# Moving the quantising of the feed-forward weights into the first attention iterations

## The edit

The quantising block is dropped. A class holds its steps, and the attention's engines call them in their own `step`, for batch 0 at one stage or another: `first(n6)` is true in iteration -6, `first(n5)` in -5, `first(n4)` in -4 and `first(n3)` in -3. The raw weights lie in parts of `x2T_all` that are not in use yet, and in `w_down`. One bank, the cross outputs' `outX`, takes the place of the two banks, so that each turned half waits for the low half of the one before. The constants are loaded by the attention block, and the feed-forward weights after them and after the first batch's rows.

```diff
         with ExitStack() as scope:
             constants = AttentionConstants(scope, nc, a, x2T_all)
-            quantise_weights(nc, a, ident, wT, w_down, constants)
-            attention(nc, a, ident, x2T_all, xmax_all, x2_dram, stacks_dram, constants)
+            weights = WeightQuantiser(scope, nc, a, ident, x2T_all, wT, w_down)
+            attention(nc, a, ident, x2T_all, xmax_all, x2_dram, stacks_dram, constants, weights)
...
+class WeightQuantiser:
+    ORDER = ("w_up", "w_down", "w_gate")
+    TURNED = ("w_up", "w_gate")
...
+    def scales(self, dve, n):
...
+        dve.tensor_reduce(self.scale[n][:], self.raw[n], AX.X, ALU.max, apply_absolute_value=True)
...
+        dve.tensor_scalar(self.scale[n][:], self.scale[n][:], 1.0 / WMAX, TINY, ALU.mult, ALU.max)
...
+        dve.reciprocal(self.inverse[n][:], self.scale[n][:]).then_inc(self.step_done, 1)
+    def integers(self, dve, n):
+        e = self.ORDER.index(n)
+        dve.wait_ge(self.step_done, 4 * e + 3)
+        wait(dve, self.value_done, e)
+        dve.tensor_tensor(self.quant, self.raw[n], self.spread(self.inverse[n]), ALU.mult).then_inc(self.step_done, 1)
+    def values(self, dve, n):
...
+        dve.tensor_tensor(self.raw[n], self.quant, self.spread(self.scale[n]), ALU.mult).then_inc(self.value_done, 1)
+    def turn(self, pe, bank, f):
+        n, k, h = self.TURNED[f // self.N_FILLS], (f // 2) % KT, f % 2
+        pe.wait_ge(self.value_done, self.ORDER.index(n) + 1)
+        wait(pe, self.lo_done, f)
...
+            ins = pe.transpose(bank[:, j * P:(j + 1) * P], ...)      # 3 of them
+    def high(self, act, bank, f):
+        act.wait_ge(self.turned, f + 1)
+        act.activation(self.part(0, f), bank[:, 0:self.HALF], ACT.Copy).then_inc(self.hi_done, 1)
+    def low(self, dve, bank, f):
+        dve.wait_ge(self.hi_done, f + 1)
+        dve.tensor_tensor(self.part(1, f), bank[:, 0:self.HALF], self.part(0, f).bitcast(F32), ALU.subtract)
...
 SP:   at its start                      + weights.load_ident(sp); constants.load_weights(sp, constants.names)
       after load_x(n6)                  + if first(n6): weights.load(sp)
 ACT:  at its start                      + constants.load_columns(act); constants.load_rows(act)
       after even_self(n4, 1)            + if first(n3): high 4
       after copy_xT(n6)                 + if first(n3): high 5;  if first(n4): high 2
       after hi_keys_self(n6)            + if first(n3): high 6
       after exp_self(n5, 1)             + if first(n3): high 7;  if first(n4): high 3
       after hi_queries_self(n6)         + if first(n5): high 0
       after copy_probs(n5, 1)           + if first(n5): high 1
 DVE:  after pick_self(n4, 1)            + if first(n3): low 4
       after residual(n4, 0)             + if first(n3): low 5;  if first(n4): low 2
       after max_self(n5, 1)             + if first(n3): low 6
       after lo_with_bias(n6, "Ks")      + if first(n3): low 7;  if first(n4): low 3
       after reciprocal_self(n5, 0)      + if first(n4): integers("w_gate")
       after lo_with_bias(n6, "Qs")      + if first(n5): low 0; integers("w_down"); low 1; values("w_down"); scales("w_gate")
                                         + if first(n6): scales("w_up"); integers("w_up"); values("w_up"); scales("w_down")
       after values_with_bias(n4, 2)     + if first(n4): values("w_gate")
 PE:   after self_values(n4, 1)          + if first(n3): turn 4
       after transpose_x(n6)             + if first(n3): turn 5;  if first(n4): turn 2
       after self_scores(n5, 1)          + if first(n3): turn 6;  if first(n4): turn 3
       after values_cross(n4, 0)         + if first(n3): turn 7
       after project_T(n6, "Qs")         + if first(n5): turn 0
       after transpose_probs(n5, 1)      + if first(n5): turn 1
       cross_values(n, 0) of batch 0     + wait for all eight low halves
```

More of the change, by code:

```diff
@@ L232, in load_rows @@
         eng.dma_start(self.alibi_r, self.a["alibi_r"]).then_inc(self.const_ld, 16)
-def quantise_weights(nc, a, ident, wT, w_down, constants):
+class WeightQuantiser:
+    ORDER = ("w_up", "w_down", "w_gate")
+    TURNED = ("w_up", "w_gate")
     NB = KT * F // QBLK
[L238 to L324, removed]
@@ L327, in attention, with __init__, blocks @@
-def attention(nc, a, ident, x2T_all, xmax_all, x2_dram, stacks_dram, constants):
+    HALF = F // 2
+    N_FILLS = 2 * KT
+    def __init__(self, ctx, nc, a, ident, x2T_all, wT, w_down):
+        self.a, self.ident, self.wT, self.w_down = a, ident, wT, w_down
+        n = KT * F
+        after_weights, after_alibi = 2 * KT * D, (L + H * L) // 2
+        def blocks(ap):
+            return ap.rearrange("p (b e) -> p b e", e=QBLK)
+        self.raw = {"w_gate": blocks(x2T_all[:, 0, after_weights:after_weights + n]),
+                    "w_up": blocks(x2T_all[:, 1, after_alibi:after_alibi + n]),
+                    "w_down": w_down[:].rearrange("p t (b e) -> p (t b) e", e=QBLK)}
+        self.quant = blocks(x2T_all[:, 1, after_alibi + n:after_alibi + n + n // 2].bitcast(I16))
+        self.scale = {n: ctx.enter_context(nc.sbuf_tensor(f"scale_{n}", [P, self.NB], F32)) for n in self.ORDER}
+        self.inverse = {n: ctx.enter_context(nc.sbuf_tensor(f"inverse_{n}", [P, self.NB], F32)) for n in self.ORDER}
+        self.loaded = {n: ctx.enter_context(nc.semaphore(f"loaded_{n}")) for n in self.ORDER}
+        self.ident_ld, self.step_done, self.value_done, self.turned, self.hi_done, self.lo_done = (
+            ctx.enter_context(nc.semaphore(n))
+            for n in ("ident_ld", "w_step_done", "w_value_done", "w_turned", "w_hi_done", "w_lo_done"))
@@ new lines, in load_ident, with load, spread @@
+    def load_ident(self, sp):
+        sp.dma_start(self.ident[:], self.a["ident"]).then_inc(self.ident_ld, 16)
+    def load(self, sp):
+        for n in self.ORDER:
+            sp.dma_start(self.raw[n].rearrange("p (t b) e -> p t (b e)", t=self.a[n].shape[0] // P),
+                         self.a[n].rearrange("(t p) i -> p t i", p=P)).then_inc(self.loaded[n], 16)
+    def spread(self, ap):
+        return ap[:].rearrange("p (b o) -> p b o", o=1).broadcast_to([P, self.NB, QBLK])
+    def scales(self, dve, n):
+        e = self.ORDER.index(n)
+        dve.wait_ge(self.loaded[n], 16)
+        dve.tensor_reduce(self.scale[n][:], self.raw[n], AX.X, ALU.max, apply_absolute_value=True)\
+            .then_inc(self.step_done, 1)
+        dve.wait_ge(self.step_done, 4 * e + 1)
+        dve.tensor_scalar(self.scale[n][:], self.scale[n][:], 1.0 / WMAX, TINY, ALU.mult, ALU.max)\
+            .then_inc(self.step_done, 1)
+        dve.wait_ge(self.step_done, 4 * e + 2)
+        dve.reciprocal(self.inverse[n][:], self.scale[n][:]).then_inc(self.step_done, 1)
@@ new lines, in integers @@
+    def integers(self, dve, n):
+        e = self.ORDER.index(n)
+        dve.wait_ge(self.step_done, 4 * e + 3)
+        wait(dve, self.value_done, e)
+        dve.tensor_tensor(self.quant, self.raw[n], self.spread(self.inverse[n]), ALU.mult).then_inc(self.step_done, 1)
+    def values(self, dve, n):
+        e = self.ORDER.index(n)
+        dve.wait_ge(self.step_done, 4 * e + 4)
+        dve.tensor_tensor(self.raw[n], self.quant, self.spread(self.scale[n]), ALU.mult).then_inc(self.value_done, 1)
@@ new lines, in part @@
+    def part(self, p, f):
+        n, k, h = self.TURNED[f // self.N_FILLS], (f // 2) % KT, f % 2
+        return self.wT[n][p][:, k, h * self.HALF:(h + 1) * self.HALF]
+    def turn(self, pe, bank, f):
+        n, k, h = self.TURNED[f // self.N_FILLS], (f // 2) % KT, f % 2
+        pe.wait_ge(self.value_done, self.ORDER.index(n) + 1)
+        wait(pe, self.lo_done, f)
+        rows = self.raw[n].rearrange("p (t b) e -> p t (b e)", t=FT)
+        for j in range(FT // 2):
+            ins = pe.transpose(bank[:, j * P:(j + 1) * P], rows[:, h * (FT // 2) + j, k * P:(k + 1) * P], self.ident[:])
+        ins.then_inc(self.turned, 1)
@@ L328, in attention @@
+    def high(self, act, bank, f):
[3 more added lines that the diff above has]
+        dve.wait_ge(self.hi_done, f + 1)
+        dve.tensor_tensor(self.part(1, f), bank[:, 0:self.HALF], self.part(0, f).bitcast(F32), ALU.subtract)\
+            .then_inc(self.lo_done, 1)
+def attention(nc, a, ident, x2T_all, xmax_all, x2_dram, stacks_dram, constants, weights):
     with ExitStack() as ctx:
@@ L443, in wait_drain, with first @@
                 eng.wait_ge(drained[bank], n.fills(use) + 1)
+        turn_bank = outX[:].rearrange("p k l -> p (k l)")
+        def first(n):
+            return n is not None and not n.looped and n.off == 0
         block = ctx.enter_context(nc.Block())
@@ L448, in _ @@
         def _(sp):
+            weights.load_ident(sp)
+            constants.load_weights(sp, constants.names)
             def load_x(n):
@@ L535, in step @@
                     load_x(n6)
+                if first(n6):
+                    weights.load(sp)
                 if n3:
@@ L645, in _ @@
         def _(act):
```

(66 more changed lines are left out.)

## The computation

```python
def lpbq_dequant(w):                       # what the change moves
    O, I = w.shape
    wb = w.reshape(O, I // 32, 32)
    s = jnp.maximum(jnp.max(jnp.abs(wb), axis=-1, keepdims=True) / 7.0, 1e-12)
    return (jnp.clip(jnp.round(wb / s), -8.0, 7.0) * s).reshape(O, I)

def ffn(x, w_gate, w_up, w_down):          # w_gate, w_up: (768, 256); w_down: (256, 768)
    x = act_qdq(x)
    up = act_qdq(x @ lpbq_dequant(w_up).T)
    gate = act_qdq(x @ lpbq_dequant(w_gate).T)
    gate = act_qdq(gate * fixed_qdq_u16(jax.nn.sigmoid(gate)))
    return act_qdq(gate * up) @ lpbq_dequant(w_down).T

x = layernorm(x + self_attention(x))       # x: (32, 112, 256), 16 heads of 16
x = layernorm(x + cross_attention(x, ctx)) # ctx: (32, 375, 256); softmax over the queries
x = layernorm(x + ffn(x, w_gate, w_up, w_down))
```

## Where the time went without the edit

| | |
|---|---|
| time, median of 3 runs | 1104.57 us (1101.99 to 1105.56) |
| the profiled execution, its time | 1103.74 us |
| its span | 1101.9 us |
| PE busy | 1004.1 us (91%) |
| DVE busy | 892.7 us (81%) |
| ACT busy | 891.0 us (81%) |
| POOL busy | 533.8 us (48%) |

### Its profile

How to read it: one execution, slowest core, us unless ns; L and a number is a source line. 1 busy time by engine, 2 the same in 40 slices (tenths; PEclk the granted TensorE clock), 3 DMA queues, 4 the chain that set the end, 5 groups by cost and what they waited for, 6 DMA issues and landing times. The chain is left out here.

```text
span 1101.9 us, 28772 instructions
## 1 busy us (share of the span) xinstructions
PE 1004.1 (91%) x7910; PEld 854.6 (78%) x7910; DVE 892.7 (81%) x1983; ACT 891.0 (81%) x3030; POOL 533.8 (48%) x588
## 2 busy tenths in 40 slices
PE   1468999999999999999999999999779989797997
PEld 0357888888888888888888888877469978686897
DVE  7346888888888888888888888888645689899698
ACT  1367999999999999999999999997526699553894
POOL 0123456555565565546554655564400067677243
PEclk9989999999999999999999999999779999999799
DMA  6127766677677766776667667764300000000233
GB/s 180 50 75 207 201 185 192 191 203 193 175 201 194 196 179 191 197 192 188 186 193 204 187 181 198 204 185 121 86 9 0 1 1 1 1 0 1 65 106 96
DMA packets 138145, 149.15 MB, mean 135 GB/s; under 512 B 17282, under 2 KB 137826, under 8 KB 138088
## 3 DMA queue, kind: packets, MB, share of 16 engines
q1 hardware_dynamic: 136128, 148.04, 47.9%
q10 hardware_dynamic: 1960, 0.42, 0.3%
HBM read 94.47 MB, written 53.94 MB: 135 GB/s over the span
## 5 line engine op out<-in xcount | busy, mean ns | idle before, releaser
L668 ACT ACTIVATE Ps<-score,nmax_s 112x112 f32<-112x112 f32 x512 | 174.8, 399 | 10.7 <-DVE nmax_s L862 10.7
L576 POOL TENSOR_TENSOR Ph<-Px 125x448 f32<-125x448 f32 x128 | 146.4, 1144 | 72.0 <-ACT Px L687 69.5
L679 ACT ACTIVATE Px<-score,nmax_h 125x112 f32<-125x112 f32 x512 | 172.6, 369 | 0.7 <-DVE nmax_h L855 0.3
L593 POOL TENSOR_TENSOR Vn<-Vx,rZc 125x128 f32<-125x128 f32 x192 | 77.0, 402 | 188.3 <-DVE x L951 85.8
L855 DVE TENSOR_REDUCE nmax_c<-score 125x8 fp32r<-125x896 f32 x128 | 138.9, 1085 | 20.3 <-PE score L1139 19.3
L583 POOL TENSOR_TENSOR Ps<-Ps,rZs 112x896 f32<-112x896 f32 x64 | 107.7, 1683 | 83.2 <-DVE rZs L900 42.1
L687 ACT ACTIVATE Px<-score 125x896 f32<-125x896 f32 x128 | 119.7, 935 | 17.7 <-PE score L1150 9.8
L1139 PE MATMUL score<-QxS,KxS 96*125 96x224 f32 x768 | 128.1, 290 | 3.8 <-DMA QxS<-Qx_parts 2.3
L668 ACT ACTIVATION_READ_ACCUMULATOR Ps<-score,nmax_s 112x1 f32 x512 | 129.5, 253 | 0.0
L1139 PEld LDWEIGHTS score<-QxS,KxS 96*125 96x125 f32 x768 | 103.2, 191 | 22.0 <-issue 11.1
L679 ACT ACTIVATION_READ_ACCUMULATOR Px<-score,nmax_h 125x1 f32 x512 | 114.3, 223 | 0.0
(11 more groups left out here) (229 smaller groups left out, 3051.1 us busy)
## 6 DMA issues: line engine op xcount, KB each, us to landing
KxS<-Kx_parts SPq DMA_DIRECT2D x192, 187.5 KB, 3.4
Kx_parts<-Kx SPq DMA_DIRECT2D x64, 375.0 KB, 3.9
ctx_in<-in_ctx SPq DMA_DIRECT2D x32, 375.0 KB
KsS<-Ks_parts SPq DMA_DIRECT2D x192, 56.0 KB, 2.2
QsS<-Qs_parts SPq DMA_DIRECT2D x96, 112.0 KB, 3.0
QxS<-Qx_parts SPq DMA_DIRECT2D x192, 56.0 KB, 3.5
Ks_parts<-Ks SPq DMA_DIRECT2D x32, 224.0 KB, 1.9
Qs_parts<-Qs SPq DMA_DIRECT2D x32, 224.0 KB, 3.1
```

The source lines that it names most:

```text
L576: pool.tensor_tensor(Ph[p][:], Px[u % NPX][:, :, 0:L // 2], Px[u % NPX][:, :, L // 2:L], ALU.add)\
L593: pool.tensor_tensor(Vn[u % NPX][:], Vx[n.par][:, c, P * t:P * (t + 1)].rearrange("s (h e) -> s h e", h=OCT), rZc[u % NPX][:].rearrange("s ...
L668: ins = act.activation(Ps[:, g, :], score[slot][0:L, h // QUAD, (h % QUAD) * L:(h % QUAD + 1) * L], ACT.Exp, bias=nmax_s[:, g:g + 1], accu ...
L679: ins = act.activation(Px[u % NPX][:, h, :], score[SLOT_OF[f"C{u}"]][0:C, h // QUAD, (h % QUAD) * L:(h % QUAD + 1) * L], ACT.Exp, bias=max ...
```

## A guess before measuring

The prediction took the kernel to be bound by latency where the change acts, not by an engine. Its terms, -20 + 1.7 + 2.5 + 4, gave about -12 us: 1092.5 us, range 1085.5 to 1098.

## Timing with the edit

The edit hardly moved the run time (-0.39%).

The changed kernel takes 1100.81 us (median of 7 runs, 1098.58 to 1101.9), the kernel before 1105.21 us (7 runs). The ratio is 0.9961 (95% interval 0.9947 to 0.9975): 4.4 us faster, where 12 us were forecast. Its profiled execution took 1100.81 us, with a span of 1099.0 us.

The account below looks back on a forecast made before the run.

Parts of the forecast that it names:

- attention starts earlier: Start of kernel: attention, waiting behind the quantising block, starts at about 12.5 us instead of 32.66, 20 us removed.
- given back in iteration -5: Iteration -5: 7.1 us of inserted VectorE work meets 5.38 us of idle time, costing about 1.7 us.
- in iteration -4: Iteration -4: VectorE stalls some 2.5 us at a low half whose high half ScalarE makes after its second eight exponentials.
- in iteration -3: Iteration -3: the same low-half stall, in the busier iteration that pays for four fills, counted at 4 us.
- bytes over the rate of the busy windows: Start: 2.5 MB left at the first two windows' rate take about 10.5 us, plus 2 us for the biases' small transfers.
- Iteration -6: Iteration -6: the moved VectorE passes, 8.3 us, fit the idle time of 8.51 us.
- The other side: Eight fills: PE, ScalarE and VectorE lock for 2.6 us each, 21 us return, 1105.5 us; chance of within 0.3% 0.05.

## Looking back

### Why the prediction was wrong

The forecast was 1092.5 us, 12 us faster; measured were 4.4 us. The sign and the form of the sum were right (a large piece off the front, part of it given back in the first iterations of the attention, nothing later). Three of its four terms were too kind. They are read from the traces as the lead, which is how much earlier the first self maximum of a batch starts than in the kernel before: 15.9 us at batch 0 (iteration -5), 12.3 at batch 1, 6.4 at batch 2, 2.8 at batch 3, and about 3 from there to the end.

| term | forecast | in the traces | what it was |
|---|---|---|---|
| attention starts earlier | 20 | 15.9 | last constants at 15.6 us, not 12.5; a table load of 1.28 us now on the path |
| given back in iteration -5 | 1.7 | 3.55 | overrun of DVE 1.3, and matmuls at the low clock 2.2 |
| in iteration -4 | 2.5 | 5.9 | low half 3: 3.0; behind it 2.9, from the fills 4 and 5, the clock, and DVE and POOL side by side |
| in iteration -3 | 4 | 3.6 | low halves 6 and 7 and turn 7: 2.75 |

Of the 9 us that the sum was off in the traces, 4.1 lie in the start, 3.4 in iteration -4 and 1.9 in iteration -5; iteration -3 was 0.4 us better.

**The main cause of the small gain** is that 13.05 of the 15.9 us won at the start are given back in iterations -5 to -3 by the quantising steps put there. With all steps left out 0.6 us were given back by batch 3. In the time of the whole kernel the difference is smaller: without the steps it took 1094.06 us, 11.1 below the kernel before, in place of 4.4. The largest single part of that, 5.9 us, is not the amount of the steps but where they stand in each engine's order. A fill is a turn on PE, a high half on ACT and a low half on DVE, and there are eight, 0 to 7. With low halves 3 and 6 and the whole of fill 7 moved behind instructions that don't need them, iterations -4 and -3 gave back 5.9 us less for the same work (3.1 and 2.75), and the kernel took 1094.71 us, 10.5 us below the kernel before on its chip. The sizes are those of single traces: with the same steps in the same places, iteration -4 gave back 5.3 to 5.9 us in two traces and iteration -3 2.7 to 4.3 in five; moved, they gave back 2.8 and 0.8. With the gate weights' scales moved one iteration on, the overrun of iteration -5 fell by 0.9 us.

**The start.** The step failed that took bytes over the rate of the busy windows (2.5 MB in 10.5 us, and 2 us on top). A part of the constants goes in 1960 packets of the scalar engine's queue with 0.42 MB in all, and the last of them was there at 15.6 us. Holding the 2.4 MB of weights back until the constants were there brought DVE's start from 15.59 to 14.76 us only, so sharing the engines was the smaller part; in that run the DMA engines were busy for 0.37 of the time from 12 to 14 us and for 0.04 from 14 to 14.7, so bytes were not what the last constant waited for. What it was stays open. And the prediction took ACT's first instruction as the mark, but left out the table load: in the kernel before ACT did it at 7.81 us while it had nothing else to do; now it stands between the last constant and the first function, 1.28 us. The Trainium skill, in "ScalarE: Activation LUTs", section "What ACT_TABLE_LOAD costs", has about 1283 ns for the load, as here, and another 1380 ns of draining behind it; of that this trace shows nothing, as the first function starts at 16.93 us, 0.01 us after the load's end.

**Iteration -6** came as forecast: its 8.3 us of passes lay in 8.51 us of idle time and nothing moved.

**Iteration -5.** The forecast charged only the part of the put-in DVE work that its idle time could not hold, 1.7 us. That overrun came, at 1.3 us: from the projection of the self queries to the self outputs 13.40 us in place of 12.08. The step that failed is to put what stands behind it at nothing. In the changed kernel PE ran the two groups of matmuls behind the late self outputs at a granted clock of 0.50, 2.05 and 1.91 us in place of 1.12 and 1.03, and the stretch from there to the next maximum took 5.80 us in place of 3.57. That this is the clock and not the steps is shown by the run with the loads held back: the same steps, the clock up, 3.54 us. The Trainium skill, in "TensorE: Matmul & The Clock Gate", section "What's actually happening", has the throttled level (1.2 GHz) as the default and 2.4 GHz as what activity earns; the traces agree in the two levels. The same steps got the level back at 52.6 us in one run and at 61.2 in another, and iteration -5 gave back 1.3 to 3.55 us in five traces with the same steps, so this term can't be promised to the tenth.

**Iteration -4.** The stall was forecast where it is and as long as it is: 2.5 us, DVE measured 2.48. The step that failed is to charge DVE's wait alone, as the iteration's loss. Behind it the values came late, PE stood 3.88 us and its projection came 3.04 us late, and the rest of the iteration took 2.87 us more than before. With low half 3 moved the projection was on time to the hundredth (5.46 us after the batch's maximum) and the iteration lost 2.8 us: the stall was worth its 3 us, and the rest, which the forecast put at nothing, stayed. Of that rest 0.9 us lie between the self outputs and the next maximum, where the fills 4 and 5 stand. The two DVE passes of the iteration had been held against idle times of 1.61 and 2.01 us at the duration they had with POOL idle, 1.76 us; one of them took 2.61 us, and POOL's normalising beside the other took 3.08 in place of 1.68. And the granted clock was 0.50 from 70 to 78 us; in the run with the loads held back, with the same steps and the clock up from 70 us on, the stretch from the projection to the self outputs took 11.92 us in place of 13.21 (before, 11.26). How the rest divides among these was not tested by itself.

**Iteration -3** was forecast at 4 us, a count with no row behind it, and lost 3.6. The cause is the one named, a low half behind ACT's exponentials, with one more lock: turn 7 stands in PE's order in front of the cross keys and waits for low half 6, which waits for ACT's first eight exponentials (2.63 us of PE). That the size came out so near is in part luck: other traces with the same steps lost 2.7 to 4.3 us.

**The other side**, that each of the eight fills locks PE, ACT and DVE together and 21 us come back, did not come: five of the eight fills fell mostly into waits that were there anyway (two of them, 4 and 5, stand between the self outputs and batch 2's maximum, which took 3.54 us in place of 2.62). The three others, numbers 3, 6 and 7, are the ones that the runs found.

### What to carry to other kernels

A gap in one engine's timeline is room only for an instruction whose inputs are there when the gap opens. Check each inserted step against what its producer does just before it, on the producer's own in-order list: one 0.56 us instruction behind sixteen exponentials cost 3.1 us, and moving it with two more such steps took the gain from 4.4 to 10.5 us. When a block ahead of the main loop is dropped, list what it did in passing, such as table loads and the time that small transfers had to land. And don't stop at the stall: with it gone, 2.8 us of iteration -4's loss were still there. Look at how long the instructions of other engines take beside the new ones, and at the clock that PE runs at afterwards.

### What the runs showed of the hardware

- DVE and POOL slow each other down, but only for some operations. POOL's 112x896 multiply took 1.68 us alone and 3.08 us beside DVE's integer pass (a tensor-tensor with both inputs in SBUF), which kept its 1.71 us; in the run with the gate weights' scales moved, where a reduction with one input stood there instead, it took 1.68. DVE's pass from int16 took 1.76 us in the quantising block and 2.61 us beside POOL, whose 112x256 addition took 2.24 us beside it in place of 0.74. DVE's scaling of a 128x512 weight took 1.98 us before, beside a memset of POOL, and 0.43 us after, with POOL idle. The Trainium skill, in "GPSIMD Engine Reference", section "Specifications", names this contention for DVE instructions with two SBUF inputs or in a two-port mode. The rows with two inputs and with one agree; whether the scaling, with one input, ran in such a mode no run here shows.

```profile
66.17 1.70 DVE L276 TENSOR_REDUCE scale_w_gate<-x2T_all 128x48 f32<-128x1536 f32 x1
...
72.09 2.62 DVE L293 TENSOR_TENSOR x2T_all<-x2T_all,scale_w_gate 128x1536 f32<-128x1536 int16 x1
```

(timeline of DVE, with the scales moved. POOL's multiply began at 66.33 us and took 1.68, a second one began at 71.40 and took 1.69, and its addition at 73.04 took 2.25.)

- The time at which the last constants land moves by a us between executions of kernels with the same start: DVE began at 15.33 to 16.32 us in six of them.
- The last small transfer can land when the DMA engines are almost idle: with the loads held back they were busy for 0.04 of the time from 14 to 14.7 us, and DVE's wait for the last constant ended at 14.76.
- The same steps can meet either level of TensorE's clock. In five traces with the same steps in iteration -5, the stretch from the self outputs to the next maximum took 5.80, 5.23, 5.13 and 5.02 us where the two groups of matmuls at its start ran at the lower level, and 3.54 us where they ran at the full one.
